# Attention, feed-forward and selective scan on one chip: work moved between VectorE, GpSimd and TensorE, and more PSUM banks for scores

### What is the reference?

```python
x = x + attention(layernorm(x))        # 16 heads of 8, features proj**2 * exp(clip(...)), causal sums
x = x + ffn(layernorm(x))              # fp4 blocks of 16 on input, hidden layer and weights
x = x + mixer(layernorm(x))            # below
x = x + ffn(layernorm(x))              # the same weights

# in attention
poly = proj ** 2 * inv_sqrt_m
exp_arg = jnp.clip(proj * sqrt_2s - s, -20.0, 20.0)
prf = jnp.exp(exp_arg) * inv_sqrt_m
# in the mixer: a convolution of 4 taps by channel, then 16 states for each of 256 channels
xc = jax.lax.conv_general_dilated(xp.transpose(0, 2, 1), conv_w, (1,), [(D_CONV - 1, 0)], ...)
xc = jax.nn.silu((xc + conv_b[:, None]).transpose(0, 2, 1))
dA = jnp.exp(dt[..., None] * A)
dBu = (dt * u)[..., None] * Bm[:, :, None, :]       # the "drive"
h = dA_t * h + dBu_t                                # the scan over 256 steps
y = jnp.einsum('lbdn,bln->bld', hs, Cm)             # the "read-out"
```

### What does the change do?

- Of the 16 drives of a sequence, five (3, 6, 9, 12, 15) are made by GpSimd. dt times u is now stored in SBUF, and ScalarE copies it to PSUM, where VectorE reads it for the other eleven.
- The last three steps of rounding the feed-forward weights go from VectorE to GpSimd, in halves, and the eight clips of the first sequence that VectorE made do too.
- The convolution is no longer a product on ScalarE and three multiply-adds on VectorE for each half of the channels: GpSimd multiplies the weights by the taps once, and TensorE adds up four shifted products in PSUM.
- Heads are paired otherwise: the projection of a pair reads only its 32 rows, the first sequence's projections are issued two by two, and the context is summed for two pairs at a time, whose four heads write to four different quarters of the bank's partitions.
- The first sequence's scores use banks 1, 2 and 5, 6 in turn. The second sequence uses projection bank 0 alone and context bank 3, so that bank 4 is left to the first mixer.
- In the last feed-forward layer ScalarE computes Silu itself, and VectorE's gate step is left out there; the rounding of two tiles of the hidden layer goes from GpSimd to VectorE. The orders of all engines are changed to suit.

```diff
+SLOT_BUFFERS = 4
+S_BUFFERS = 4
...
-PROJ_BANKS, SCORE_BANK, CONTEXT_BANK = (0, 3), 1, 4
+PROJ_BANKS, SCORE_BANKS, CONTEXT_BANK = (0, 3), (1, 5), (4, 3)
+
+TWO_SCORE_BANKS = 8
 FIRST_BANK = (4, 0)
+
+POOL_DRIVES = (3, 6, 9, 12, 15)
+ATT_BANK = (7, 1)
...
+def proj_bank(n):
+
+    return PROJ_BANKS[n % 2 if n < PAIRS else 0]
+
+
+def score_bank(n):
+    return SCORE_BANKS[n % 2 if n < TWO_SCORE_BANKS else 0]
...
-    return (4 * (pair // 2) + pair % 2, 4 * (pair // 2) + pair % 2 + 2)
+    first = 8 * (pair // 4) + 4 * (pair % 2) + pair // 2 % 2
+    return (first, first + 2)
+
+
+def rows_of(pair):
+    first = 32 * (2 * (pair // 4) + pair % 2)
+    return slice(first, first + 32)
...
+            def taps(first):
+
+                pool.wait_ge(loaded, 16 * LOADS)
+                for tap in (first, first + 1):
+                    pool.tensor_tensor(wtap[:, tap], wtap[:, tap], wxp[:], ALU.mult
+                                       ).then_inc(taps_done, 1)
...
+            def make_drive(b, s):
+                m = STATES * b + s
+                pool.wait_ge(dtu_done.sem, dtu_done.at(b, 1))
+                pool.wait_ge(b_loaded[s // ROW_GROUP], 16 * (b + 1))
+                if m >= DRIVES:
+                    pool.wait_ge(state_done.sem, m + 1 - DRIVES)
+                pool.tensor_tensor(drive[:, m % DRIVES], dtu_sb[:, b],
+                                   b_row[:, s].unsqueeze(1).broadcast_to([P, DT, SEQ]), ALU.mult
+                                   ).then_inc(pool_drive_done, 1)
...
+            clip(0, 0)
+            clip(0, 1)
+            round_weights(0, 1)
+            clip(0, 2)
+            clip(0, 3)
+            round_weights(0, 0)
+            round_weights(1, 0)
+            clip(0, 4)
+            clip(0, 5)
+            round_weights(1, 1)
+            round_weights(2, 1)
+            round_weights(2, 0)
+            clip(0, 6)
+            clip(0, 7)
             clip(1, 0)
             clip(1, 1)
+            taps(0)
+            taps(2)
+            residual_plus_bias(0)
             clip(1, 2)
...
             read_out(0, 0)
+            make_drive(0, 3)
             read_out(0, 1)
             read_out(0, 2)
+            deviation_b(1)
             read_out(0, 3)
-            deviation_b(1)
             read_out(0, 4)
+            make_drive(0, 6)
             read_out(0, 5)
+            make_drive(0, 9)
             read_out(0, 6)
             read_out(0, 7)
...
+            def ffn_silu(b, t):
+
+                f = ffn[b]
+                act.wait_ge(f.gates_ps.sem, f.gates_ps.at(1, t + 1))
+                act.activation(f.h[:, t], bank[:, f.gate_bank[1] + t, 0:HID], ACT.Silu
+                               ).then_inc(f.silu_done.sem, 1)
...
+            def copy_dtu(b):
+                act.wait_ge(dtu_done.sem, dtu_done.at(b, 1))
+                act.activation(bank[:, FIRST_BANK[b] + 2],
+                               dtu_sb[:, b].rearrange("p c t -> p (c t)"), ACT.Copy
+                               ).then_inc(dtu_copied.sem, 1)
...
-                elif n == 6:
-                    dve.tensor_tensor(wq, wq, wround, ALU.add).then_inc(derived, 1)
-                elif n == 7:
-                    dve.tensor_tensor(wq, wq, wround, ALU.subtract).then_inc(derived, 1)
-                elif n == 8:
-                    dve.tensor_tensor(blocks(wq), blocks(wq), across(scale, nb), ALU.mult
-                                      ).then_inc(derived, 1)
...
-            def clip(b, j):
-                n = PAIRS * b + j
...
-            def convolve(b, c):
-
-                x = bank[:, FIRST_BANK[b] + 2 + c, 0:SEQ]
-                dve.wait_ge(tapped_done.sem, tapped_done.at(b, c + 1))
-                for delay in range(1, TAPS):
-                    tap = TAPS - 1 - delay
-                    if delay > 1:
-                        dve.wait_ge(conv_steps.sem, conv_steps.at(b, (TAPS - 1) * c + delay - 1))
-                    dve.scalar_tensor_tensor(
-                        conv[:, b, c, delay:], x[:, 0:SEQ - delay], convw[:, c, tap:tap + 1],
-                        conv[:, b, c, delay:], ALU.mult, ALU.add).then_inc(conv_steps.sem, 1)
...
+            def project_pairs(q):
+
+                pe.wait_ge(znt_done.sem, znt_done.at(0, 1))
+                if q:
+                    pe.wait_ge(sq_done.sem, 2 * q)
+                else:
+                    pe.wait_ge(attention_loaded, 16 * ATTENTION_LOADS)
+                for j in (2 * q, 2 * q + 1):
+                    pe.matmul(bank[:, proj_bank(j)], omega[rows_of(j), j // 2 % 2],
+                              znt[rows_of(j), 0], start=True, stop=True).then_inc(proj_ps.sem, 1)
...
+            def context(b, q):
...
+                    for j in (2 * q, 2 * q + 1):
+                        for h in range(2):
+                            head = heads_of(j)[h]
+                            side, quarter, below = head // 8, head % 8 // 2, head % 2
+                            first = CPITCH * head - CROWS * below
+                            columns = vext[:, b, k].rearrange(
+                                "p h e -> p (h e)")[:, first:first + CTILE]
+                            o = bank[CTILE * quarter:CTILE * (quarter + 1), CONTEXT_BANK[b],
+                                     SEQ * side + P * k:SEQ * (side + 1)]
+                            scored = s_sb[:, (PAIRS * b + j) % S_BUFFERS, h]
+                            last = pe.matmul(o, columns,
+                                             scored[:, 0:SEQ] if k == 0 else scored[:, SEQ:],
+                                             start=(k == 0 and below == 0),
+                                             stop=(k == 1 and below == 1))
+                last.then_inc(ctx_ps.sem, 2)
...
+                pe.wait_ge(taps_done, TAPS)
                 for c in range(DT):
-                    pe.matmul(bank[:, FIRST_BANK[b] + 2 + c, 0:SEQ],
-                              wxp[:, c * P:(c + 1) * P], xnt_b[:, b], start=True, stop=True
-                              ).then_inc(xp_ps.sem, 1)
+                    for delay in range(TAPS):
+                        last = pe.matmul(bank[:, FIRST_BANK[b] + 2 + c, delay:SEQ],
+                                         wtap[:, TAPS - 1 - delay, c * P:(c + 1) * P],
+                                         xnt_b[:, b, 0:SEQ - delay], start=(delay == 0),
+                                         stop=(delay == TAPS - 1))
+                    last.then_inc(xp_ps.sem, 1)
...
+            project_pairs(0)
+            project_pairs(1)
+            transpose_zn(1)
             scores(0, 0)
-            project(0, 3)
-            project(0, 4)
             scores(0, 1)
-            transpose_zn(1)
+            project_pairs(2)
             scores(0, 2)
+            scores(0, 3)
             context(0, 0)
-            project(0, 5)
-            scores(0, 3)
-            project(0, 6)
+            project_pairs(3)
+            scores(0, 4)
+            scores(0, 5)
             context(0, 1)
-            scores(0, 4)
+            project(0)
+            ffn_weights(0)
             context(0, 2)
-            project(0, 7)
-            project(1, 0)
-            scores(0, 5)
+            scores(0, 6)
+            scores(0, 7)
+            project(1)
+            ffn_weights(1)
```

More of the change, by code:

```diff
@@ L83, in at, with pairs_out, pool_driven @@
         return (self.per * b + n) * self.unit
+def proj_bank(n):
+    return PROJ_BANKS[n % 2 if n < PAIRS else 0]
+def score_bank(n):
+    return SCORE_BANKS[n % 2 if n < TWO_SCORE_BANKS else 0]
+def pairs_out(n):
+    return max([m + 1 for m in range(n) if score_bank(m) == score_bank(n)], default=0)
+def pool_driven(n):
+    return sum(m % STATES in POOL_DRIVES for m in range(n))
 def blocks(values):
@@ L213, in build @@
         derived = sem("weights_derived")
+        rounded = [sem(f"weights_rounded_{part}") for part in range(2)]
         exp_a = sem("exp_of_a_log")
@@ L257, in __init__ @@
                 self.down_bank = first + 3
+                self.x_bank = (first + 3 if b == 0 else first, first)
                 self.xq = sb(name + "_xq", [P, TILES * C])
@@ L373, in dtu, with wait_drives @@
             return bank[:, FIRST_BANK[b] + 2].rearrange("p (c t) -> p c t", t=SEQ)
+        dtu_sb = half_x
+        def wait_drives(engine, n):
+            by_pool = pool_driven(n)
+            if n > by_pool:
+                engine.wait_ge(drive_done, n - by_pool)
+            if by_pool:
+                engine.wait_ge(pool_drive_done, by_pool)
         rows_dram = nc.dram_tensor("b_and_c_rows", (SEQS, BC, SEQ), F32).ap()
@@ L418, in _ @@
             load(wglu[:], glu_w_t)
+            load(wtap[:], conv_w_t.partition_broadcast(P))
             def rows(b):
@@ L718, in copy_xqt @@
                 act.wait_ge(f.xt_ps.sem, f.xt_ps.at(layer, 1))
-                act.activation(f.xqt[:], bank[:, f.gate_bank[layer], 0:SEQ], ACT.Copy).then_inc(f.xt.sem, 1)
```

(118 more changed lines are left out.)

450 lines of the change are left out of this document (218 added, 232 removed).

### Where does the old version spend its time?

One profiled execution on the slowest core, in us unless ns is written; L12 is line 12 of the kernel. 1 busy time (PEld: TensorE's weight loads), 2 busy tenths in 40 slices (PEclk: granted clock), 3 DMA queues, 4 the chain that ended last, 5 costly groups with the idle time before them and its releaser, 6 DMA issues. The chain is left out here.

```text
span 206.7 us, 2238 instructions; the slowest of 8 cores (201.9 to 206.7 us)
## 1 busy us (share of the span) xinstructions
PE 151.9 (73%) x589; PEld 79.0 (38%) x589; DVE 164.8 (80%) x323; ACT 105.8 (51%) x233; POOL 74.9 (36%) x106
## 2 busy tenths in 40 slices
PE   5999889999979653595358596909649866656764
PEld 2345344455545433452234242303115233323454
DVE  2479999886777956399899999979999974689970
ACT  2133767648485133559873848955254823233233
POOL 3600000011742075100686955618477832200700
PEclk9999999999999999679557998785996996585855
DMA  5660000000000000003898000889100000000001
GB/s 114 196 128 0 0 2 3 0 2 0 3 0 0 0 5 2 0 0 52 136 333 298 3 0 6 113 310 344 47 0 0 0 0 0 0 0 0 2 3 51
DMA packets 7678, 11.11 MB, mean 54 GB/s; under 512 B 2537, under 2 KB 5490, under 8 KB 7666
## 3 DMA queue, kind: packets, MB, share of 16 engines
q1 hardware_dynamic: 7122, 10.71, 19.3%
q10 hardware_dynamic: 544, 0.26, 0.5%
HBM read 10.64 MB, written 0.33 MB: 53 GB/s over the span
## 5 line engine op out<-in xcount | busy, mean ns | idle before, releaser
L1731 PE MATMUL bank<-read,ident 128*128 128x512 f32 x64 | 38.6, 728 | 14.7 <-POOL read L543 14.3
L543 POOL TENSOR_TENSOR read<-state,c_row 128x512 f32<-128x512 f32 x32 | 40.1, 1271 | 20.3 <-DVE state L1293 17.5
L1293 DVE TENSOR_TENSOR_SCAN state<-bank,drive 128x512 f32<-128x512 f32 x32 | 37.9, 1209 | 0.5 <-ACT bank L834 0.2
L834 ACT ACTIVATE bank<-conv,neg_a 128x255 f32<-128x255 f32 x64 | 27.6, 466 | 18.5 <-DVE state L1293 17.1
L1731 PEld LDWEIGHTS bank<-read,ident 128*128 128x128 f32 x64 | 13.2, 228 | 35.1 <-POOL read L543 25.0
L1282 DVE TENSOR_TENSOR drive<-bank,b_row 128x512 f32<-128x512 f32 x32 | 20.7, 673 | 1.9 <-DMA b_row<-b_and_c_rows 1.9
L532 POOL TENSOR_SCALAR expf<-expf 128x512 f32<-128x512 f32 x8 | 5.7, 716 | 42.9 <-DVE expf L1107 32.0
L1578 PE MATMUL bank<-znt,omega 128*128 128x512 f32 x32 | 16.7, 623 | 0.9 <-ACT sqf L681 0.9
L553 POOL TENSOR_SCALAR ffn_rounded<-ffn_magic 128x352 f32<-128x352 bf16 x3 | 3.7, 1240 | 36.1 <-ACT ffn_magic L731 36.1
L1127 DVE TENSOR_TENSOR s_sb<-bank,causal 128x512 f32<-128x512 f32 x16 | 11.0, 687 | 4.5 <-PE bank L1597 4.4
L679 ACT ACTIVATE expf<-bank,minus_s,root2s 128x512 f32<-128x512 f32 x16 | 12.4, 776 | 3.3 <-DVE feat L1117 1.7
(11 more groups left out here) (189 smaller groups left out, 278.8 us busy)
## 6 DMA issues: line engine op xcount, KB each, us to landing
b_row<-b_and_c_rows SPq DMA_DIRECT2D x8, 512.0 KB, 10.9
c_row<-b_and_c_rows SPq DMA_DIRECT2D x8, 512.0 KB, 10.7
omega<-omega_t_dram SPq DMA_DIRECT2D x1, 512.0 KB, 5.6
xa<-x_dram ACTq DMA_DIRECT2D x2, 128.0 KB, 3.2
out_dram<-x SPq DMA_DIRECT2D x2, 128.0 KB, 1.8
wqkv<-w_qkv_t_dram SPq DMA_DIRECT2D x1, 192.0 KB
b_row<-w_down_dram SPq DMA_DIRECT2D x1, 176.0 KB, 4.8
b_row<-w_gate_dram SPq DMA_DIRECT2D x1, 128.0 KB, 4.2
```

Source lines behind the costliest of these rows:

```text
L543: pool.tensor_tensor(read[:, m % READ_BUFFERS], state[:, m % STATE_BUFFERS], c_row[:, s].unsqueeze(1).broadcast_to([P, DT, SEQ]), ALU.mult ...
L834: last = act.activation(decay(m)[:, c, 1:], dt[:, b, c, 1:], ACT.Exp, scale=neg_a[:, c, s:s + 1])
L1293: dve.tensor_tensor_scan(state[:, m % STATE_BUFFERS].rearrange("p c t -> p (c t)"), bank[:, FIRST_BANK[b] + m % DECAYS], drive[:, m % DRIV ...
L1731: pe.matmul(bank[:, FIRST_BANK[b] + 3], ident[:], read[:, m % READ_BUFFERS].rearrange("p c t -> p (c t)"), start=(s == 0), stop=(s == STAT ...
```

### What were the times without the change?

| measure | value |
|---|---|
| time, median of 3 | 207.89 us (207.18 to 208.03) |
| the profiled execution's own time | 208.47 us |
| its span, slowest of 8 cores | 206.7 us |
| TensorE matmul busy | 151.9 us (73%) |
| VectorE busy | 164.8 us (80%) |
| ScalarE busy | 105.8 us (51%) |
| GpSimd busy | 74.9 us (36%) |
| first scan begins, last scan begins | 103.0 and 165.4 us |

### What happened to the run time?

The kernel now needs 1.9% more time.

The changed kernel takes 211.74 us (median of 4, 210.69 to 213.19) against 207.96 us for the kernel before: a ratio of 1.0186, 95% interval 1.0126 to 1.0247. It is 1.9% slower, where 196 us had been forecast.

What follows compares the result with a forecast made beforehand. TensorE, with VectorE beside it, was taken to bound the attentions, and VectorE the scans. The terms -6 - 7 + 2 - 1 = -12 us gave 195.9 us (196), range 188 to 204.5 us.

Steps and rivals of the forecast that it cites:

- TensorE gets 9.5 us back in the attentions, of which 6 count: In the attentions, paired projections give TensorE back 4.2 us and context products 5.3; 6 of 9.5 us counted.
- The scans win 7 us, and 2 us are lost between: Scans: VectorE loses 9.5 us of drives and convolution, 7 counted; ahead of them convolution and dt-times-u copy lose 2 us.
- The last layer wins 1 us: Last layer: VectorE loses a gate step, a table load is added; 1 us won.
- GpSimd becomes the pace, 211 us: Both stages: GpSimd's clips, weight rounding and drives make TensorE and VectorE wait; kernel ends at 211 us; slower had chance 0.08.

### Why was the prediction wrong?

The forecast was 196 us, 12 us less than before. The kernel took 211.74 us, 3.8 us more.

**The main cause.** The change makes each projection contract over the 32 rows that hold its heads, instead of over 128 rows with zeros. That lowered TensorE's granted clock in the attentions from 1.00 (2.4 GHz) to a mean of 0.83 over 20 to 80 us, in stretches at 1.2 GHz. With the zeros put back and nothing else, the changed kernel took 207.11 us, a ratio of 0.9926 to the kernel before instead of 1.0186. With the 32 rows put alone into the kernel before, that one went from 208.05 to 218.61 us. The one projection bank doesn't lower the clock: with two banks it stayed at 0.83.

The 4.6 us between 211.74 and 207.11 need not all belong to the rows. In the profiled execution of the changed kernel four cores were granted 0.81 instead of full clock from 129 us on, after both attentions, and these four were the slowest. Where no core of either profile stood at 0.81, with two projection banks in both kernels, the zeros took the time from 209.97 to 207.37 us, 2.6 us. What brings the 0.81 was not found.

The rows explain why the kernel came out slower than before. They don't explain the whole miss: with the zeros back and the clock at 0.95, 207.11 us is still 11 us above the forecast. By the stretches of the traces, about 4 us of it belong to the first step that follows and about 8 to the second, and the tail gave 2 back; their causes are read from the trace and not isolated.

**TensorE gets 9.5 us back in the attentions, of which 6 count.** This is the first step that failed. It priced paired projections and four-fold context products by rows of the kernel before, all taken at a clock of 1.00, and held that clock fixed. The products themselves did what was said: at full clock two projections of 32 rows took 1.13 us side by side where two of 128 rows took 1.98, and sixteen context instructions 0.86 us. The first attention became 4.1 us shorter. But from the first context copy to the copy of B, C and dt the kernel took 3.1 us more, and the features began 2.9 us later; in place of 6 us won, about 2 us were lost before that copy. With the zeros back 1.9 us were won there (89.6 us instead of 91.4), so 6 was too much at a high clock too. Why the features begin later was not tested.

The Trainium skill, page "TensorE: Matmul & The Clock Gate", Part 1, says that a monitor gates the clock by how busy the array has recently been. The trace agrees that the clock is a result of the instruction stream, but "busy" there can't be the busy time of the profile alone: in the kernel before with 32 rows TensorE was busy 22.68 of 23 us and was granted 0.50 all the while, and in the changed kernel with 128 rows, most of them zeros, it was busy 16.39 of 20 us and was granted 1.00.

**The scans win 7 us, and 2 us are lost between.** This is the second step that failed: from the copy of B, C and dt to the last scan 5 us should have been won, and 3 us were lost (71.4 us before, 74.5 after, and 74.5 with the zeros back too, so the rows have no part in it). The sum took 9.5 us of work off VectorE, ten drives and one convolution. The drives did go (22 left, of 673 ns; GpSimd made the ten at 1311 ns against the 1271 assumed). But the new order brought part of the other sequence's feed-forward layer into this stage: VectorE's busy time just ahead of the copy fell from 11.2 to 5.1 us, and that behind it only from 69.3 to 65.4. And VectorE now idles 5.9 us ahead of the first scan, where it idled 0.8, in part waiting for TensorE's products of that layer at a clock of 0.56 (0.74 before). From first to last scan 4.5 us were won, and the stretch before it grew by 7.5 us. These belong together: with the scan put ahead of that layer it came about 7 us earlier after the copy, the scans took 65.0 us instead of 57.3, and the kernel 212.56 us. What the waits alone cost was not isolated. The convolution was priced too high: its added products of one sequence cost TensorE 2.5 us (3.6 for sixteen instructions, 1.1 for four before) and not 4.9.

**The last layer wins 1 us.** The stretch behind the last scan's start won 0.8 us, 1.6 on the four cores that never stood at 0.81, and 3.2 with the zeros back.

**GpSimd becomes the pace, 211 us.** This rival, in which clips, weight rounding and drives on GpSimd hold up the other engines, gave the right time for the wrong reason. VectorE's feature products wait 4.9 us for GpSimd's clips in all, but with those clips left on GpSimd and only the rows changed the kernel was already faster than before. In the scans VectorE stays the fuller engine (54.2 of 57.3 us, GpSimd 50.9), and from 112 to 170 us of the changed kernel's profile it waits for GpSimd on no core. What the clips cost was not tested.

### What carries over to other kernels?

Cutting a product down to the rows that hold data can cost more than it saves: look at the granted clock of the stretch before and after, not only at instruction times, and try the zero-padded form, which at full clock took the same time where products stand singly (1.10 against 1.09 us here). A sum worked out from rows at full clock holds only if the new instruction stream keeps that clock. Before a gain between two marks is counted, look on the far side of both marks: here 7 us of work had only changed sides. And read the clock of every core before a difference is put down to an edit: here the same edit gained 4.6 us with four cores at 0.81 in the profile it was compared with, and 2.6 us, in kernels with two projection banks, without any.

### What did the runs show of the hardware?

- The same projections, in the same order, on 32 of 128 rows took the clock of 20 to 80 us from 1.00 to 0.80 (median of 8 cores) and the kernel from 208.05 to 218.61 us. What the chip counts inside was not shown.
- In the profiled execution of the changed kernel, cores 0, 1, 6 and 7 were granted 0.81 in 129 to 142 us where core 4 was granted 1.00, so the lower level fell on some cores of each die and not on others. From the last scan on these four took 41.2 us (median), the other four 39.7, and the kernel with 128 rows, which has the same code there, 38.1. So a part of the 4.6 us lies far from the edited line. What brings the 0.81, and whether the change has a part in it, stays open.
- VectorE's feature product slows down beside GpSimd. In the changed kernel, core 0:

```profile
32.59 0.74 DVE L1212 SCALAR_TENSOR_TENSOR sqf<-expf,scale_f,sqf 128x512 f32<-128x512 f32 x1
...
37.03 1.25 DVE L1212 SCALAR_TENSOR_TENSOR sqf<-expf,scale_f,sqf 128x512 f32<-128x512 f32 x1
...
46.60 1.31 DVE L1212 SCALAR_TENSOR_TENSOR sqf<-expf,scale_f,sqf 128x512 f32<-128x512 f32 x1 [1.21 <-POOL expf L600]
46.65 1.85 POOL L577 TENSOR_TENSOR wtap<-wtap,wxp 128x256 f32<-128x256 f32 x2
```

  The one at 46.60 us begins with GpSimd's products of two tensors and takes 1.31 us instead of 0.74. Five of the 16 take 1.10 to 1.31 us on this core, and over the 16 of core 6 the mean went from 745 (in the kernel before) to 917 ns, 2.7 us in all. The Trainium skill, page "GPSIMD Engine Reference", section Specifications, says that GpSimd shares its SBUF interfaces with VectorE and contends with VectorE instructions that have two SBUF inputs; these rows agree, though not every product beside GpSimd is slow. That it cost time at the end was not shown.
